# A written-out order of three engines for the last tile's step and the drain behind it, in a two-layer graph kernel

**Profiler page.** The page is one execution under the profiler, slowest core; times in us unless marked ns, Lnnn a source line. Parts: engine busy times, 40 slices in busy tenths (PEclk is TensorE's granted clock), DMA queues, the critical chain, the costliest instruction groups (busy, mean ns, idle before and its releaser), DMA issues.

```text
span 946.3 us, 14424 instructions
## 1 busy us (share of the span) xinstructions
PE 744.3 (79%) x3611; PEld 480.0 (51%) x3612; DVE 704.3 (74%) x2942; ACT 355.0 (38%) x1289; POOL 346.9 (37%) x417
## 2 busy tenths in 40 slices
PE   1276887778677877787887878787797899999997
PEld 1034555544455554454555445454465476666664
DVE  6766777767766777677676777777676589989897
ACT  1022344333433344334333443344335244444442
POOL 1013323232322223223322233223322777777770
PEclk9979899989998989999789998999898799999999
DMA  9999999999999999999999999999931456666662
GB/s 297 410 422 419 419 422 421 423 420 423 423 424 420 421 421 418 418 415 407 413 410 418 406 412 407 418 414 407 413 152 33 125 172 179 185 183 185 176 185 74
DMA packets 67700, 321.99 MB, mean 340 GB/s; under 512 B 12984, under 2 KB 46867, under 8 KB 51232
## 3 DMA queue, kind: packets, MB, share of 16 engines
q1 hardware_dynamic: 44160, 293.88, 76.2%
q0 software_dynamic: 13056, 17.43, 7.6%
q10 hardware_dynamic: 10400, 9.74, 3.1%
HBM read 306.09 MB, written 17.07 MB: 341 GB/s over the span
## 4 chain that ended last, share of the span: by engine, by line
DMA 62%; PE 16%; issue 7%; DVE 6%; POOL 5%; SPq 2%; ACT 1%; POOLq 0%; ACTq 0%; DVEq 0%
DMA big<-in_adj_dram 59%; PE p_pack L733 10%; POOL big L1007 5%; DMA big<-row_table,lists 2%; SPq L269 2%; PE p_u L1070 2%; DMA x_rows<-in_x_dram 1%; PE p_u L1063 1%; PE p_row L1070 1%; PE p_hT L1035 1%; DVE big L1211 1%; PE p_gT L1051 1%; DVE big L1228 1%; DVE big L1221 0%; PE p_row L718 0%
## 5 line engine op out<-in xcount | busy, mean ns | idle before, releaser
L733 PE MATMUL p_pack<-big,pack_w 128*128 128x512 fp8e5 x1024 | 290.4, 432 | 140.8 <-DMA big<-in_adj_dram 127.3
L322 POOL DMA_INDIRECT h0g<-h_table,nbr x192 | 191.5, 997 | 474.7 <-ACT nbr L565 398.8
L733 PEld LDWEIGHTS p_pack<-big,pack_w 128*128 128x128 fp8e5 x1024 | 99.8, 103 | 279.3 <-issue 192.1
L1007 POOL DMA_INDIRECT big<-row_table,lists x144 | 145.4, 1010 | 59.2 <-issue 41.9
L393 DVE MAX8 tops<-p_pack 128x8 f32<-128x256 f32 x128 | 48.9, 424 | 129.7 <-PE p_pack L733 129.4
L533 ACT ACTIVATE nbr<-keys 128x1 uint32<-128x1 f32 x64 | 13.0, 203 | 350.9 <-DVE keys L428 350.9
L692 PE MATMUL p_u<-wselfT,big 128*128 128x256 f32 x256 | 71.0, 402 | 0.0
L718 PE MATMUL p_row<-w_gat_and_heads,big 128*128 128x264 f32 x256 | 67.7, 387 | 0.6 <-ACT rows L609 0.6
L665 PEld LDWEIGHTS p_u<-beyond,mapT_all 128*128 128x128 f32 x256 | 49.5, 243 | 18.6 <-issue 8.3
L397 DVE FIND_INDEX8 found<-tops,p_pack 128x8 uint32<-128x256 f32 x128 | 52.6, 424 | 0.0
L692 PEld LDWEIGHTS p_u<-wselfT,big 128*128 128x128 f32 x256 | 49.1, 214 | 4.5
(11 more groups left out here) (170 smaller groups left out, 1428.9 us busy)
## 6 DMA issues: line engine op xcount, KB each, us to landing
big<-in_adj_dram SPq DMA_DIRECT2D x128, 2048.0 KB, 18.3
row_table<-rows ACTq DMA_DIRECT2D x64, 132.0 KB, 9.7
big<-row_table SPq DMA_DIRECT2D x32, 264.0 KB, 3.0
x_rows<-in_x_dram SPq DMA_DIRECT2D x8, 1024.0 KB, 12.8
out_dram<-big SPq DMA_DIRECT2D x24, 256.0 KB, 2.8
h0g<-h_table,nbr POOLq DMA_INDIRECT x192, 6.3
big<-row_table,lists POOLq DMA_INDIRECT x144, 3.2
out_dram<-wselfT SPq DMA_DIRECT2D x8, 256.0 KB, 3.2
```

Of the source, the lines that this page charges most:

```text
L322: nc.gpsimd.indirect_dma_start(out=h0g[r][:, j:j + 1], out_offset=None, in_=h0_dram[:, :], in_offset=bass.IndirectOffsetOnAxis(ap=nbr[r][: ...
L733: last = nc.tensor.matmul(p_pack[:], pack_w[:, block_no, :], low_bytes(n % HALVES)[:, i, :], start=(block_no == 0), stop=(block_no == BLOC ...
L1007: nc.gpsimd.indirect_dma_start(out=dst, out_offset=None, in_=row_dram[:, :], in_offset=bass.IndirectOffsetOnAxis(ap=lists[r][:, n:n + 1], ...
```

**Old kernel.**

| what | before |
|---|---|
| median of three runs | 948.83 us |
| the profiled execution, its own time | 948.23 us |
| its span in the profile | 946.3 us |
| mean granted clock of TensorE, share of full speed | 0.923 |
| busy: TensorE, VectorE, ScalarE, GpSimd | 79%, 74%, 37%, 37% |
| share of the chain that ended last: adjacency transfers | 59% |
| stretch 645 to 705 us: granted clock, DMA share | 0.91, 0.84 |
| stretch 705 to 721 us: granted clock, DMA share | 0.79, 0.03 |
| stretch 721 to 735 us: granted clock, DMA share | 1.00, 0.15 |
| stretch 735 to 777 us: granted clock, DMA share | 0.88, 0.50 |

**Task.**

```python
h = relu(layernorm(x))
s = adj @ h[:, 0]                                     # one number per row
x = x + relu(h @ w_self.T + s[:, None] * w_neigh.sum(1))
h = relu(layernorm(x))
Wh = (h @ W).reshape(n, 4, 64)                        # four heads
e = leaky_relu(sl[:, None] + sr[None, :])             # sl, sr = Wh . a_l, Wh . a_r, per head
alpha = softmax(where(adj + eye > 0, e, -inf))
x = x + elu(alpha @ Wh)
```

**Modification.** Up to the step of tile `LAST - 1` the order is as before. From there on VectorE, ScalarE and TensorE follow a written-out list of stages and tiles. `update` becomes `update_rows` (up to the new `x`) and `update_stats` (its mean and variance); in the steps before, the two still follow each other. The ten unread products before the last `pack_second` and the six before the last `spread_extras` are gone; the four before `turn_second` of the last two tiles stay.

```diff
-            def run(eng, *stages):
+            def run(eng, *stages, until=None):
...
-                for t in range(total + max(lag for _, lag in stages)):
+                for t in range(total + max(lag for _, lag in stages) if until is None else until):
                     step(t // depth, t % depth)
...
+        LAST = TILES - 1
+
+        def at_tile(stage, t):
+            stage(t // RING, t % RING)
...
-            def update(k, r):
+            def update_rows(k, r):
...
                 step(nc.vector.scalar_tensor_tensor(x_tile(k, r), y, 0.0, x_tile(k, r), ALU.max, ALU.add), 3)
-                step(nc.vector.bn_stats(st1[r][:], x_tile(k, r)), 4)
+
+            def update_stats(k, r):
+                t = num(k, r)
+                nc.vector.bn_stats(st1[r][:], x_tile(k, r)).then_inc(upd_step, 1)
+                wait_alone(dve, upd_step, t * UPD + 4)
                 if later_round(k):
                     wait_alone(dve, g_ready, t - RING + 1)
                 nc.vector.bn_aggr(mv1[r][:], st1[r][:]).then_inc(mv_ready, 1)
...
-            run(dve, (name_extras, 2), (update, 4), (map_extras, 1), (norm, 4), (search, 0), (sort, 0), (mark, 0))
+            run(dve, (name_extras, 2), (update_rows, 4), (update_stats, 4), (map_extras, 1), (norm, 4), (search, 0), (sort, 0), (mark, 0),
+                until=LAST)
+            at_tile(name_extras, LAST - 2)
+            at_tile(map_extras, LAST - 1)
+            at_tile(update_rows, LAST - 4)
+            at_tile(update_stats, LAST - 4)
+            at_tile(name_extras, LAST - 1)
+            at_tile(norm, LAST - 4)
+            at_tile(update_rows, LAST - 3)
+            at_tile(update_stats, LAST - 3)
+            at_tile(search, LAST)
+            at_tile(norm, LAST - 3)
+            at_tile(sort, LAST)
+            at_tile(mark, LAST)
+            at_tile(update_rows, LAST - 2)
+            at_tile(map_extras, LAST)
+            at_tile(update_stats, LAST - 2)
+            at_tile(name_extras, LAST)
+            at_tile(norm, LAST - 2)
+            for t in (LAST - 1, LAST):
+                at_tile(update_rows, t)
+                at_tile(update_stats, t)
+                at_tile(norm, t)
...
-                (first_norm, 2), (copy_hT, 3), (copy_gT, 5), (deviation, 4), (write_rows, 6), (second_norm, 4))
+                (first_norm, 2), (copy_hT, 3), (copy_gT, 5), (deviation, 4), (write_rows, 6), (second_norm, 4), until=LAST)
+            at_tile(list_neighbours, LAST - 1)
+            at_tile(count_extras, LAST - 1)
+            at_tile(keep_maps, LAST - 2)
+            at_tile(pick_extras, LAST - 2)
+            at_tile(first_norm, LAST - 2)
+            at_tile(copy_hT, LAST - 3)
+            at_tile(copy_gT, LAST - 5)
+            at_tile(write_rows, LAST - 6)
+            at_tile(copy_hT, LAST - 2)
+            at_tile(keep_maps, LAST - 1)
+            at_tile(deviation, LAST - 4)
+            at_tile(pick_extras, LAST - 1)
+            at_tile(second_norm, LAST - 4)
+            at_tile(first_norm, LAST - 1)
+            at_tile(deviation, LAST - 3)
+            at_tile(write_rows, LAST - 5)
+            at_tile(copy_gT, LAST - 4)
+            at_tile(second_norm, LAST - 3)
+            at_tile(copy_hT, LAST - 1)
+            at_tile(list_neighbours, LAST)
+            at_tile(count_extras, LAST)
+            at_tile(write_rows, LAST - 4)
+            at_tile(copy_gT, LAST - 3)
+            at_tile(first_norm, LAST)
+            at_tile(deviation, LAST - 2)
+            at_tile(pick_extras, LAST)
+            at_tile(keep_maps, LAST)
+            at_tile(second_norm, LAST - 2)
+            at_tile(copy_hT, LAST)
+            at_tile(write_rows, LAST - 3)
+            at_tile(copy_gT, LAST - 2)
+            at_tile(deviation, LAST - 1)
+            at_tile(second_norm, LAST - 1)
+            at_tile(write_rows, LAST - 2)
+            at_tile(copy_gT, LAST - 1)
+            at_tile(write_rows, LAST - 1)
+            at_tile(deviation, LAST)
+            at_tile(second_norm, LAST)
+            at_tile(copy_gT, LAST)
+            at_tile(write_rows, LAST)
...
             def spread_extras(k, r):
                 t = num(k, r)
-                if t == TILES - 1:
-                    stay_busy(p_cnt, 6)
...
                     n = 2 * t + s
-                    if n == 2 * TILES - 1:
-                        stay_busy(p_cnt, 10)
...
-                (pack_first, 0), (first_places, 1), (pack_second, 0))
+                (pack_first, 0), (first_places, 1), (pack_second, 0), until=LAST)
+            at_tile(spread_extras, LAST - 2)
+            at_tile(turn_first, LAST - 3)
+            at_tile(first_product, LAST - 4)
+            at_tile(turn_second, LAST - 5)
+            at_tile(table_product, LAST - 6)
+            at_tile(pack_first, LAST)
+            at_tile(first_places, LAST - 1)
+            at_tile(turn_first, LAST - 2)
+            at_tile(spread_extras, LAST - 1)
+            at_tile(first_product, LAST - 3)
+            at_tile(pack_second, LAST)
+            at_tile(table_product, LAST - 5)
+            at_tile(turn_second, LAST - 4)
+            at_tile(first_product, LAST - 2)
+            at_tile(turn_first, LAST - 1)
+            at_tile(table_product, LAST - 4)
+            at_tile(turn_second, LAST - 3)
+            at_tile(first_places, LAST)
+            at_tile(first_product, LAST - 1)
+            at_tile(spread_extras, LAST)
+            at_tile(table_product, LAST - 3)
+            at_tile(turn_first, LAST)
+            at_tile(sum_flags, LAST)
+            at_tile(turn_second, LAST - 2)
+            at_tile(table_product, LAST - 2)
+            at_tile(turn_second, LAST - 1)
+            at_tile(table_product, LAST - 1)
+            at_tile(first_product, LAST)
+            at_tile(turn_second, LAST)
+            at_tile(table_product, LAST)
```

**Forecast.** One chain from last pack through search, update and row write to the next stage's first gather was taken to set the end; savings of 0.9 and 1.4 us, about 2.4 us, gave 946.4 us, between 943.2 and 949.0.

**Effect.** The kernel needs nearly the same time, 0.37% more.

| what | before | after |
|---|---|---|
| median | 948.83 us (7 runs, 946.15 to 951.04) | 951.88 us (7 runs, 950.31 to 953.93) |
| ratio, 95% interval | | 1.0037, 1.0024 to 1.005 |
| the profiled execution, its own time | 948.23 us | 953.93 us |
| its span in the profile | 946.3 us | 951.9 us |

The kernel became slower by 3 us, outside the forecast range and on the side that had a chance of 0.08. The profiled execution of after is the slowest of its seven, so its trace shows the loss enlarged: its span is 5.6 us longer, the median 3 us.

The account below looks back on a forecast made before the run.

Parts of the forecast that it names:

- The search 0.8 us later: Before the last search: updates of tiles 59 and 60 and names of tile 62 fill VectorE, delaying it some 0.8 us.
- The last map and the last update earlier: Behind the last search: map ends about 714.3 instead of 714.68 us; last update begins about 0.9 us before 725.29.
- its gather alone: Favourable case at the last update: if it waits only for its gather, 5 us are saved; no separate chance given.
- The way from the last update to the row write 1.4 us shorter: Tail of the stage: 7.03 us before, 5.6 us by the operations' durations alone, so 1.4 us saved.
- all that follows was to move with the first gather of the next stage: Start of the next stage: everything behind its first gather, at 735.01 us before, should shift with that gather.
- The other side: Last pack and tail: without ten products TensorE's clock falls, pack 3.58 not 1.98 us, about 949.5 us; slower by over 0.3%: 0.08.

Follow-up runs that it names:

- products in all gaps: New order plus unread products in TensorE's idle gaps: six behind tile 62's places, five before the last tile's places, twelve instead of four before the last turn_second; 949.25 us.
- products in the first gap alone: New order plus six unread products right behind the places of tile 62, where TensorE sat idle for 1.05 us; 950.97 us, ratio 1.0021.

**Why the prediction was wrong.**

The forecast was 946.4 us, 2.4 us less, as a sum of 0.9 us for an earlier last update and 1.4 us for a shorter way from there to the last row write (together 2.3); the kernel took 951.88 us, 3 us more. The main cause of the slowdown is TensorE's clock: sixteen products that nobody reads were taken out, and between and behind the small products of the last tiles the granted clock was lower. Over the last pack of adjacency it was 0.50 instead of 1.00, and the pack took 3.52 us instead of 1.96 and started later, behind products that had slowed down as well; from the last update of `x` to the last row write it was 0.82 instead of 1.00. The step of the sum that failed is that it put the removal of these products at nothing and took the drain at durations of the full clock.

Two runs show the cause from both sides. The old order with nothing but the sixteen products taken out took 950.72 us (ratio 1.0019, 1.0007 to 1.0031), with the last pack at 3.50 us. The new order with products put into three of its gaps took 949.25 us, not to be told from the kernel before (1.0006, 0.9995 to 1.0018), with the last pack at 1.96 us. So the missing products alone account for about 1.8 of the 3 us, and nearly all of the loss is gone when the gaps of the new order are filled; how much each gap costs no run separates.

The steps one by one:

- The search 0.8 us later because VectorE has more to do before it. In the kernel as changed this was not the limit: VectorE waited 1.57 us for the pack. With products in all gaps it was, as forecast: VectorE ran without a pause from 700.64 us up to the search, which came at 706.57 us, 0.16 us later than before, or 0.5 us counted from the landing of the last data.
- The last map and the last update earlier, by 0.4 and 0.9 us. With products in all gaps the last update starts 0.97 us earlier, the map's last operation 1.3 us, with data that landed 0.3 us earlier; and the update waits for TensorE's product, not for its gather alone. In the kernel as changed the update starts 4.31 us later. Four unread products that stayed stand on this path, ahead of tile 62's last products: they took 1.91 us at the lower clock both in the changed kernel and with all gaps filled, so even there the clock was not held throughout (0.90 from the last search to the last update).
- The way from the last update to the row write 1.4 us shorter (7.03 to 5.6). The size was right at the full clock: 5.71 us with products in all gaps. In the kernel as changed it was 6.59, since the last table product took 2.02 us at the lower clock. But this term was put on the path that sets the end: all that follows was to move with the first gather of the next stage. This step failed whatever the clock does. With all gaps filled the first gather came 1.94 us earlier, the third only 0.89: that stage gets going only when VectorE's table operation of 2.53 us is over, and VectorE comes to it by way of the last norm and a count of the tiles to be summed anew, not by way of the row write. From the last update to the third gather it was 13.70 us before, 13.68 in the changed kernel and 13.78 with all gaps filled. With that operation cut from 2304 to 192 elements a partition (which leaves scores out) the second gather fell from 2.38 to 1.32 us in the old order and from 3.36 to 1.21 in the new one, and the new order came to 947.69 us (0.9978, 0.9966 to 0.999). So without that cut the order could bring 0.5 to 0.9 us by its traces, not 2.4, and its median shows none of it.
- The other side, a clock that falls before the last pack (3.58 instead of 1.98 us) and in the tail, was named, at 949.5 us, a price of 0.7 us net; a time slower by over 0.3% had a chance of 0.08. Its mechanism is what happened: the tail gave no gain (25.99 us from the last search to the row write, 25.91 in the old kernel). Its chance and its price were too small. The ten products had filled idle time that the trace of the old kernel did not show as idle, because they stood in it: without them TensorE stood idle for 2.42 us before the pack of the old order, with them for 1.63. And in the new order not only the pack slowed down, by 1.56 us, but also the products now ahead of it, so that it started 1.6 us after its data had landed.

The Trainium skill (TensorE: Matmul & The Clock Gate, section What's actually happening) says that the array runs at 1.2 GHz after idle time and at 2.4 GHz once it has been kept busy, and that the point of the transition varies. The traces agree: behind the same idle time of 1.05 us four spreads took 0.92 us in the changed kernel and 0.61 us with the ten products put back directly before the pack, which stand behind those spreads.

Left open: by the traces the new order with all gaps filled should be 0.5 to 0.9 us faster than the kernel before, and its profiled execution was one of its shorter ones (947.46 us); its median of 949.25 us does not show that. In which part its other executions lose it no trace shows. With products in the first gap alone (950.97 us, 1.0021, 1.0007 to 1.0035) the share of the last pack in the loss is not fixed closer than about 1 us.

**What to carry to other kernels.**

Filler work is part of a schedule: when the order changes, the gaps move, and filler has to move with them; in its old place it may turn into real delay (951.54 us here), and taken out it gives back what it earned. A term saved at the end of a stage counts only if the next stage starts by it: follow the second and third operation of the next stage too, not only the first. And price a rearranged tail at both clocks: here the granted clock was 0.82 from the last search to the last update before the change and 0.74 after, in a stretch of small products with waits between them.

**What was not expected of the hardware.**

An indirect gather issued by GpSimd takes 1.00 us in most places of these traces and was stretched beside VectorE's table operations, which read both operands from SBUF: beside the operation of 2304 elements it took 2.17 to 3.36 us and ended 0.86 to 0.88 us after that operation, in six kernels. Beside an operation of 1.22 us that reads one operand from PSUM (L1193, at 835.25 us in the kernel before) the gather that started within it, at 835.56 us, took 1.00 us. The Trainium skill (SBUF — State Buffer, section SBUF: two separate sides) says that VectorE and GpSimd share a pair of ports, which an operation of VectorE with two SBUF inputs, or one of GpSimd that reads SBUF, holds for its whole length while the other is blocked. The traces agree: the gather's end follows the operation's end, and with the operation cut it takes 1.21 to 1.32 us, the latter beside the next table operation of 0.96 us.
